# Both score passes of a head as pairs of matmuls on two 64-row halves of the array

**Profile.** How to read it: one execution, slowest core, us unless ns; L and a number is a source line. 1 busy time by engine, 2 the same in 40 slices (tenths; PEclk the granted TensorE clock), 3 DMA queues, 4 the chain that set the end, 5 groups by cost and what they waited for, 6 DMA issues and landing times.

```text
span 190.4 us, 4824 instructions; the slowest of 8 cores (186.7 to 190.4 us)
## 1 busy us (share of the span) xinstructions
PE 173.5 (91%) x1687; PEld 99.5 (52%) x1687; DVE 165.6 (87%) x458; ACT 138.2 (73%) x212; POOL 128.2 (67%) x141
## 2 busy tenths in 40 slices
PE   3977957998998999999999999999999999988993
PEld 3842744786863444655455456545544444434563
DVE  6696657899899999899989998999999999989823
ACT  4679570322237898879887988888889898998931
POOL 8409029394369968677976888698979989980000
PEclk9999996699999999999999999999999999999999
DMA  5995075839940526151525245251605510000001
GB/s 103 290 278 214 19 196 51 311 115 222 242 142 13 146 76 175 31 176 25 177 41 162 47 155 135 67 156 60 173 32 183 134 70 4 0 4 0 5 0 55
DMA packets 7930, 21.36 MB, mean 112 GB/s; under 512 B 1406, under 2 KB 3458, under 8 KB 7778
## 3 DMA queue, kind: packets, MB, share of 16 engines
q1 hardware_dynamic: 7362, 20.74, 40.4%
q10 hardware_dynamic: 544, 0.31, 0.5%
HBM read 18.95 MB, written 1.64 MB: 108 GB/s over the span
## 4 chain that ended last, share of the span: by engine, by line
PE 65%; DVE 17%; DMA 7%; issue 5%; ACT 3%; SPq 1%; ACTq 0%; DVEq 0%
PE ps L717 14%; PE ps L677 12%; PE ps L702 12%; DVE biased_s L917 9%; PE ps L264 8%; PE ps L203 4%; PE ps L205 4%; PE ps L204 4%; DMA x_keys<-x_k 3%; DVE z L934 3%; DMA ks<-parts_k 2%; PE ps L615 2%; PE ps L759 1%; PE ps L635 1%; DVE weighted L272 1%
## 5 line engine op out<-in xcount | busy, mean ns | idle before, releaser
L591 POOL TENSOR_TENSOR z<-st,bias 128x512 f32<-128x512 f32 x70 | 88.4, 1282 | 16.9 <-ACT st L1055 16.9
L917 DVE CUSTOM_DVE_ANT_0 biased_s<-ps,bias 128x512 f32<-128x512 f32 x128 | 82.7, 685 | 7.1 <-PE ps L677 6.4
L1062 ACT ACTIVATE pT<-z 128x1024 f32<-128x1024 f32 x64 | 67.2, 1059 | 0.3
L1055 ACT COPY st<-ps 128x512 f32<-128x512 f32 x70 | 39.7, 588 | 16.0 <-PE ps L702 14.7
L677 PE MATMUL ps<-ks,qs 72*128 72x512 bf16 x128 | 41.5, 390 | 5.3 <-DMA ks<-parts_k 2.7
L717 PE MATMUL ps<-pT,vu 128*32 128x128 f32 x1024 | 41.0, 278 | 0.9 <-ACT oT L1037 0.9
L934 DVE TENSOR_TENSOR z<-ps,bias 128x512 f32<-128x512 f32 x58 | 38.6, 685 | 1.4 <-PE ps L702 1.2
L702 PE MATMUL ps<-qs,ks 98*128 98x512 bf16 x128 | 38.7, 384 | 0.9 <-DMA qs<-mT 0.7
L717 PEld LDWEIGHTS ps<-pT,vu 128*32 128x32 f32 x1024 | 24.3, 109 | 22.3 <-issue 20.1
L677 PEld LDWEIGHTS ps<-ks,qs 72*128 72x128 bf16 x128 | 11.5, 100 | 20.5 <-DVE negmax L917 11.5
L237 ACT ACTIVATE th<-ps 128x512 f32<-128x512 f32 x16 | 9.5, 595 | 16.9 <-PE ps L205 16.9
(11 more groups left out here) (113 smaller groups left out, 164.5 us busy)
## 6 DMA issues: line engine op xcount, KB each, us to landing
bias<-bias_rel SPq DMA_DIRECT2D x16, 704.0 KB, 6.4
bias<-w1T SPq DMA_DIRECT2D x4, 512.0 KB, 9.9
ks<-k_parts SPq DMA_DIRECT2D x14, 144.0 KB
w2s<-w2T SPq DMA_DIRECT2D x1, 1024.0 KB, 15.0
qs<-q_parts SPq DMA_DIRECT2D x14, 72.0 KB
k_parts<-parts_k SPq DMA_DIRECT2D x1, 768.0 KB, 7.4
q_parts<-parts_q SPq DMA_DIRECT2D x3, 128.0 KB, 7.0
ks<-parts_k SPq DMA_DIRECT2D x6, 48.0 KB
```

The lines of the kernel that those rows point to most:

```text
L591: nc.gpsimd.tensor_tensor(z[:, k % Z_BUF, n, :], st[:, at % ST_BUF, :], bias[:, (k // QT) % BIAS_BUF, off:off + Q], ALU.add).then_inc(s_ga, 1)
L917: nc.vector.tensor_tensor_reduce(biased_s[:, n, :], ps[:, n, :], bias[:, h % BIAS_BUF, off:off + 512], -1.0, HIGHEST, ALU.add, ALU.min, ne ...
L1055: nc.scalar.copy(st[:, at % ST_BUF, :], ps[:, key_bank(i // 2) + i % 2, :]).then_inc(s_mvd, 1)
L1062: nc.scalar.activation(pT[:, k % PT_BUF, :, :], z[:, k % Z_BUF, :, :], ACT.Exp).then_inc(s_e, 1)
```

**Timings so far.**

| | before |
|---|---|
| median (3 runs) | 192.48 us (191.67 to 192.99) |
| the profiled execution, time | 192.22 us |
| its span (slowest core; all: 186.7 to 190.4) | 190.4 us |
| TensorE busy | 173.5 us (91%) |
| VectorE busy | 165.6 us (87%) |
| ScalarE busy | 138.2 us (73%) |
| GpSimd busy | 128.2 us (67%) |
| chain that ended last | PE 65%, DVE 17%, DMA 7%, issue 5%, ACT 3% |
| `scores` matmuls, 72 rows x 512 columns, 128 of them | 41.5 us busy, 390 ns each |
| `key_scores` matmuls, 98 rows x 512 columns, 128 of them | 38.7 us busy, 384 ns each |
| maxima on VectorE, 128 of them | 82.7 us busy, 685 ns each; idle before them 7.1 us, 6.4 of it released by `scores` |
| granted TensorE clock, in 40 slices | nine tenths or more but for two slices of 0.6 from 28.6 to 38 us |

**Reference program.**

```python
xn = layernorm(x)                                  # x: (4, 1024, 128)
k, v, q = split(xn @ w_in, 3)                      # 16 heads of 8 columns
scores = einsum('bhqd,bhkd->bhqk', q, k) / sqrt(8)
scores = scores + tisa_bias(amplitudes, sharpness, offsets, s)   # (16, 1024, 1024)
attn = softmax(scores) @ v                         # -> (b, s, 128)
a, g = split(attn @ w_gate + b_gate, 2)
attention = a * sigmoid(g)
# experts on the same xn: 8 experts, top 2, 128 -> 2*256 -> 128
h = einsum('td,eid->tei', xn, w1);  y = h[..., 256:] * silu(h[..., :256])
experts = einsum('tei,ehi,te->th', y, w2, combine)
result = x + attention + experts
```

**Patch.**

- The two matmuls of each pass take a half of the array each (rows 0 to 63 and 64 to 127, by `tile_position`). They may then be in the array together.
- A half holds 48 rows in place of 72: of the nine products of parts the three smallest are left out (kept are part 1 of the queries with parts 1 to 3 of the keys, part 2 with 1 and 2, part 3 with 1). With the two rows of the maximum it is 50, and the zero padding is gone.
- Each half holds its own copy of the query rows, and its own 512 keys in `ks`. The second pass takes key tiles t and t + 4 in step t, not 2t and 2t + 1.
- Both waits of a pair stand ahead of its first matmul, in `scores` and in `key_scores`.
- The rows go through DRAM in their repeated form (`q_rows`, `k_rows`), and the first two heads' rows are loaded from SBUF by more DMAs, half of the key loads of head 0 and half of the loads of head 1 issued by ScalarE.
- The row maximum goes into the query rows by two DMAs for every head; before, heads 0, 1 and 15 had a copy by ScalarE from PSUM.
- The rows of ones are written once at the start by VectorE.

```diff
@@ -37,8 +37,10 @@
     NPART = 3
     RB = REL // 512
     MPART = 2
-    KC = NPART * NPART * HD
-    RPART = KC // NPART
+    HALF = P // 2
+    SHARE = (3, 2, 1)
+    ROW0 = (0, 3 * HD, 5 * HD)
+    KC = sum(SHARE) * HD
     VC = COL_TILE
     ROWS = 5
     BIAS_BUF = 5
...
@@ -51,8 +53,8 @@
     SCALE = 1.0 / float(HD) ** 0.5
     HIGHEST = 3.0e38
-    q_parts = nc.dram_tensor("q_parts", (H, NPART, HD, Q), BF16).ap()
-    k_parts = nc.dram_tensor("k_parts", (H, HD, NPART, S), BF16).ap()
+    q_rows = nc.dram_tensor("q_rows", (H, KC, Q), BF16).ap()
+    k_rows = nc.dram_tensor("k_rows", (H, KC, S), BF16).ap()
     bias_dram = nc.dram_tensor("bias_rel", (HCOL, REL), F32).ap()
     with ExitStack() as ctx:
...
@@ -176,22 +177,28 @@
         s_bs0 = sem("bias_of_first_head_stored")
         s_wh = [sem(f"w1_high_done{e}") for e in range(E)]
         s_wl = sem("w1_rest_done")
-        s_one = sem("ones_rows_ready")
         s_rl = [sem(f"rows_loaded{i}") for i in range(ROWS)]
-        MR = slice(3 * COL_TILE, 3 * COL_TILE + MPART)
-        PAD = P // 2
-
         def rows_count(h):
-            return 32 * (h // ROWS + 1) + (32 * (NPART - 1) if h % ROWS < 2 else 0)
+            return 64 * (h // ROWS + 1) + (64 * (NPART - 1) if h % ROWS < 2 else 0)
         def load_rows(sp, h):
-            qsrc = bass.AP(q_parts.tensor, h * NPART * HD * Q, [[Q, NPART * HD], [0, NPART], [1, Q]])
-            ksrc = bass.AP(k_parts.tensor, h * NPART * HD * S, [[0, NPART], [S, NPART * HD], [1, S]])
-            sp.dma_start(qs[0:KC, h % ROWS, :], qsrc).then_inc(s_rl[h % ROWS], 16)
-            sp.dma_start(ks[0:KC, h % ROWS, :], ksrc).then_inc(s_rl[h % ROWS], 16)
+            for n in range(2):
+                rows = slice(n * HALF, n * HALF + KC)
+                sp.dma_start(qs[rows, h % ROWS, :], q_rows[h]).then_inc(s_rl[h % ROWS], 16)
+                sp.dma_start(ks[rows, h % ROWS, :], k_rows[h, :, n * S // 2:(n + 1) * S // 2]).then_inc(s_rl[h % ROWS], 16)
+
+        def load_direct_q(eng, h, m, n):
+            first = n * HALF + ROW0[m]
+            eng.dma_start(qs[first:first + SHARE[m] * HD, h, :],
+                          part(0, m)[h * HD:(h + 1) * HD].unsqueeze(1).to_broadcast([HD, SHARE[m], Q])).then_inc(s_rl[h], 16)
+
+        def load_direct_k(eng, h, m, n):
+            first = n * HALF + ROW0[m]
+            eng.dma_start(ks[first:first + SHARE[m] * HD, h, :],
+                          parts_k[h * HD:(h + 1) * HD, 0:SHARE[m], n * S // 2:(n + 1) * S // 2]).then_inc(s_rl[h], 16)
         def load_bias(sp, h):
             src = bass.AP(bias_dram.tensor, h * REL, [[1, P], [1, BW]])
...
@@ -397,6 +400,9 @@
             return k - 1 if k < FOUR else k - 2
+        def key_tile(t, n):
+            return t + QT * n
+
         def is_step(k):
             return 0 <= k < STEPS
...
@@ -446,16 +452,16 @@
                         part_n = bias_h[n * HCOL + heads.start:n * HCOL + heads.stop, :]
                         sp.dma_start(dst[:, n, :], part_n).then_inc(done, 16)
-                def load_direct_q(h, m):
-                    sp.dma_start(qs[m * RPART:(m + 1) * RPART, h, :],
-                                 part(0, m)[h * HD:(h + 1) * HD].unsqueeze(1).to_broadcast([HD, NPART, Q])).then_inc(s_rl[h], 16)
-
-                def load_direct_k(h, m):
-                    sp.dma_start(ks[m * RPART:(m + 1) * RPART, h, :],
-                                 parts_k[h * HD:(h + 1) * HD, :, :]).then_inc(s_rl[h], 16)
-
                 def store_q(m):
-                    sp.dma_start(q_parts.rearrange("h n d t -> n h d t")[m], part(0, m)).then_inc(s_pst, 16)
+                    dst = bass.AP(q_rows.tensor, (2 * KC + ROW0[m]) * Q,
+                                  [[KC * Q, H - 2], [SHARE[m] * Q, HD], [Q, SHARE[m]], [1, Q]])
+                    src = part(0, m)[2 * HD:P, :].unsqueeze(1).to_broadcast([P - 2 * HD, SHARE[m], Q])
+                    sp.dma_start(dst, src).then_inc(s_pst, 16)
+
+                def store_k(m):
+                    dst = bass.AP(k_rows.tensor, (2 * KC + ROW0[m]) * S,
+                                  [[KC * S, H - 2], [SHARE[m] * S, HD], [S, SHARE[m]], [1, S]])
+                    sp.dma_start(dst, parts_k[2 * HD:P, 0:SHARE[m], :]).then_inc(s_pst, 16)
                 sp.dma_start(x_own[:, :, :], x_q).then_inc(s_x[0], 16)
                 sp.dma_start(x_keys[:, 0:4, :], x_k[:, 0:4, :]).then_inc(s_x[1], 16)
...
@@ -465,37 +471,43 @@
                     sp.dma_start(w1n[:, es, :], w1T[:, es, :]).then_inc(s_w1[i], 16)
                 sp.dma_start(w2s[:, :, :, :], w2T).then_inc(s_w2, 16)
-                sp.wait_ge(s_z, ROWS)
-                sp.wait_ge(s_zq, 1)
+                sp.wait_ge(s_one, 2)
                 sp.wait_ge(s_p1[0], 1)
-                load_direct_q(0, 0)
+                for n in range(2):
+                    load_direct_q(sp, 0, 0, n)
                 sp.wait_ge(s_p2, 1)
-                load_direct_q(0, 1)
+                for n in range(2):
+                    load_direct_q(sp, 0, 1, n)
                 sp.wait_ge(s_bc, 1)
                 store_bias(sp, slice(0, DIRECT_BIAS), s_bs0)
                 sp.wait_ge(s_p3, 1)
-                load_direct_q(0, 2)
+                for n in range(2):
+                    load_direct_q(sp, 0, 2, n)
+                for j in range(1, G):
+                    sp.wait_ge(s_p1[j], 1)
+                load_direct_k(sp, 0, 2, 0)
+                sp.wait_ge(s_p2, G)
+                load_direct_k(sp, 0, 1, 0)
+                sp.wait_ge(s_p3, G)
+                load_direct_k(sp, 0, 0, 0)
                 sp.wait_ge(s_bs0, 16 * RB)
                 load_bias(sp, 0)
-                sp.wait_ge(s_p3, G)
                 for m in range(NPART):
-                    load_direct_k(0, m)
-                for m in range(NPART):
-                    load_direct_k(1, m)
-                for m in range(NPART):
-                    load_direct_q(1, m)
+                    load_direct_q(sp, 1, m, 0)
+                    load_direct_k(sp, 1, m, 0)
                 load_bias(sp, 1)
-                sp.dma_start(k_parts.rearrange("h d n t -> (h d) n t"), parts_k[:, :, :]).then_inc(s_pst, 16)
                 for m in range(NPART):
                     store_q(m)
+                    store_k(m)
                 store_bias(sp, slice(DIRECT_BIAS, HCOL), s_bst)
                 def load_max(h):
                     sp.wait_ge(s_mc, h + 1)
                     if h >= ROWS:
                         sp.wait_ge(s_t, 2 * QT * (h - ROWS + 1))
-                    sp.dma_start(qs[MR, h % ROWS, :].rearrange("n (t q) -> n t q", q=P),
-                                 mT[:, h % 2, :]).then_inc(s_mr[h % ROWS], 16)
+                    for n in range(2):
+                        sp.dma_start(qs[n * HALF + KC:n * HALF + KC + MPART, h % ROWS, :].rearrange("n (t q) -> n t q", q=P),
+                                     mT[:, h % 2, :]).then_inc(s_mr[h % ROWS], 16)
                 def load_first_bias(h):
                     sp.wait_ge(s_wl, min(E, (h - 1) * BW // (2 * I) + 1))
...
@@ -506,16 +518,14 @@
                         load_rows(sp, h + 1)
-                sp.wait_ge(s_pst, 16 * (NPART + 1))
+                sp.wait_ge(s_pst, 32 * NPART)
                 load_rows(sp, 2)
                 for h in range(2, BIAS_BUF - 1):
                     load_first_bias(h)
                 for k in range(LAST):
                     if (h := head_at(k, MAX_AT)) is not None:
-                        if not by_copy(h):
-                            load_max(h)
+                        load_max(h)
                         if h == 0:
-                            sp.wait_ge(s_mc, 1)
                             load_first_bias(BIAS_BUF - 1)
                             sp.dma_start(wg[:, :], w_gate).then_inc(s_late, 16)
                             for n in range(2):
...
@@ -669,38 +672,36 @@
                     h, t = divmod(k, QT)
                     if t == 0:
                         pe.wait_ge(s_rl[h % ROWS], rows_count(h))
+                    if k:
+                        pe.wait_ge(s_m, 2 * k)
+                    else:
+                        pe.wait_ge(s_vc, 1)
                     for n in range(2):
-                        if k:
-                            pe.wait_ge(s_m, 2 * k + n - 1)
-                        elif n == 1:
-                            pe.wait_ge(s_vc, 1)
-                        nc.tensor.matmul(ps[:, n, :], qs[0:KC, h % ROWS, t * P:(t + 1) * P],
-                                         ks[0:KC, h % ROWS, n * 512:(n + 1) * 512],
-                                         start=True, stop=True).then_inc(s_s, 1)
+                        nc.tensor.matmul(ps[:, n, :], qs[n * HALF:n * HALF + KC, h % ROWS, t * P:(t + 1) * P],
+                                         ks[n * HALF:n * HALF + KC, h % ROWS, :], start=True, stop=True,
+                                         tile_position=(n * HALF, 0)).then_inc(s_s, 1)
                 def key_scores(k):
```

(80 more changed lines are left out.)

**Predicted.** The prediction took TensorE and VectorE together to bound the steady stretch, busy 39.77 and 38.08 of 40 us. Its sum was 192.5 - 2 + 2 + 1.3 + 1 = 194.8 us, between 190 and 199 us.

**After the run.** The edit cost 6.8% of the run time.

| | before | after |
|---|---|---|
| median | 192.7 us (4 runs, 191.67 to 192.99) | 206.12 us (4 runs, 204.71 to 212.87) |
| ratio to before | | 1.068, 95% interval 1.059 to 1.077 |
| the profiled execution, time | 192.22 us | 206.88 us |
| its span (slowest core) | 190.4 us | 205.1 us |

A forecast was written before the change was run, and what follows sets the result against it.

The forecast's parts named there:

- -2 us for the paired passes: Score and transposed passes: two matmuls on two array halves save TensorE time, shortening VectorE's waits for scores; 2 us off.
- +2 for waits: Late heads, steps without an add after the second maximum: VectorE waits about 0.5 us, some five heads; plus 2 us.
- +1.3 for the start: Start: about five loads, 0.7 us each, precede the first bias load that the first maximum needs; plus 1.3 us.
- +1 for the drain: Drain: the last head's row maximum goes by two DMAs in place of a 0.58 us copy; plus 1 us.
- the term for the saved TensorE time: Paired passes: 2 us off; 5 us if shape changes cost next to nothing and VectorE runs at its floor.
- VectorE is near its floor in the steady stretch: Steady stretch: VectorE is busy 38.08 of 40 us, a floor at most about 5% below, some 6 us over it.
- the pair costs almost one matmul: Each pass: the second matmul, 0.22 us of TensorE before, should cost almost nothing on two halves of the array.
- changes of tile shape eat the saving where experts run: Steps with expert work: gaps like the known 0.40 and 0.20 us before weight loads leave little of the saving.

**Why the prediction was wrong.**

The prediction was 194.8 us, the sum of -2 us for the paired passes, +2 for waits, +1.3 for the start and +1 for the drain; measured were 206.1 us. The main cause of the outcome is none of these terms: TensorE ran at half of its clock for part of the time. The kernel works through 64 steps, and the stages below go by the starts of VectorE's row maxima, two per step. In the last 20 steps, which have no expert products, the granted clock fell from full to half (2.4 to 1.2 GHz) for 3.4 to 30.7 us, depending on the core. Those steps took 37.8 us on every core before, and 39.5 to 45.2 us after, 0.21 us more for each us at half clock. On the slowest core this is 6.4 of the 14.7 us by which its span grew. The failed step is the term for the saved TensorE time: it was counted as a gain of 2 us (5 us at best), and no price was put on an emptier array.

What showed it: with filler transposes in the late steps alone, the half clock between step 44 and the last maximum was gone on all eight cores (though the fillers cost as much as it, 44.1 us for the stage). With each matmul of a pair waiting only for its own bank, so that the same work kept TensorE busy for longer, it was gone on six cores and 3.4 us long on the other two; those steps took 37.1 us on the six, and the kernel 201.4 us. With both matmuls of a pass on the same half of the array, one after the other (which leaves out the scores of half of the keys), TensorE was busy 100% of the time and yet stayed at half clock for 215 to 232 us on four cores; the kernel took 304.6 us. With each pair issued twice, so that passes were as long but both halves worked, the clock was full from 40 us to the last maximum and the kernel took 212.7 and 213.9 us. These two kernels kept TensorE busy alike up to the place where the first one's clock fell, on all of its cores, at about 65 us (4.03 and 3.94 of 5 us just ahead of it). So the clock fell for want of work on the array, and how much of the array works counts beside how long TensorE is busy.

The Trainium skill, "TensorE: Matmul & The Clock Gate", in "Part 1: The HAM clock gate", says that the gate follows how busy TensorE has been recently and that idle time brings the low clock. Our late fall fits that only loosely, with TensorE busy 3.94 of 5 us and its longest pause from 145 us to the fall 0.74 us; the run on one half does not fit at all, since a fully busy engine kept the low clock, and the measurement decides.

The second place of the loss was not in the sum either: steps 8 to 16, where the row maximum of head 0 now goes by DMA, grew by 4.1 us on the slowest core. The prediction priced such a DMA for the last head and not for the first, where the DMA engines were about 90% busy with row and bias loads. From issue to use it took 7.1 us, and the transposed pass waited 2.4 us. With the rows of heads 3 and 4 loaded after that maximum, the wait was gone and those steps were 1.3 us shorter (median), the kernel 204.2 us. Most of the half clock there stayed, so the wait was not its only cause. In that kernel 3.4 us more of half clock cost 1.2 us in these steps, so for the 6.8 us on the slowest core of the changed kernel I estimate 2.4 us, which with the 1.3 us of the wait makes 3.7 of the 4.1 us. After the last maximum the slowest core had another 3.4 us at half clock and took 22.2 us, 1.5 us more than the cores without. Together half clock comes by these estimates to about 10 of the 14.7 us.

Point by point for the rest:

- That VectorE is near its floor in the steady stretch, so that little can be gained: right. The 28 steps from 16 to 44 went from 61.7 to 61.4 us though the score matmuls lost 11.8 us of TensorE time in them; VectorE was busy 58.3 us of them before and 58.7 us after. The 2 us taken off were too much; it was 0.4 us there, and 0.7 us in the last 20 steps once each matmul waited for its own bank and the clock held (37.1 against 37.8 us).
- That the pair costs almost one matmul: right, two take 0.39 us together, 0.60 us before.
- That changes of tile shape eat the saving where experts run: likely, but not shown by itself. Gaps of 0.23 us stand ahead of the full-array loads, and with each pair issued twice the middle steps took 6.8 us more than before with passes of the same length; the waits ahead of the pairs, which that kernel also has, left TensorE idle for 1.5 us of them. The Trainium skill, "TensorEngine Tiling (Array Packing)", "Key Properties", says that a switch of the tiling mode drains TensorE; by that rule, the trace agrees.
- That waits ahead of the pair cost 2 us in the late heads: about right as a direct cost. With a wait before each matmul the last 20 steps took 37.1 us, against 38.8 us to which the changed kernel's cores extrapolate at full clock. What was missed is that these waits also emptied TensorE, and so had a share in the half clock.
- That the start costs 1.3 us by the later bias load: too small, 2.9 us on the slowest core, 3.6 in the median. The wait of 4.77 us for the bias was there, but with the bias load issued first, only 0.7 us came back, as the key loads then landed late.
- That the drain costs 1 us by the last maximum's DMA: the wait was there, 1.30 us, but on cores at full clock the stage after the last maximum was 0.2 us shorter than before.

What remains open: why cores that run the same program stay at half clock for 3.4 us or for 30.7 us, why the late fall comes at 147 us on one and at 158 us on another, and what the other 2 to 3 us of the start come from.

**What to carry to other kernels.**

Where another engine is the floor, making TensorE cheaper helps little and can harm: it may leave the array so empty that the granted clock falls, and then TensorE is the bound at half speed (here 45.2 us for steps that took 37.8). Look for the stage where TensorE has least to do beside the thing that gets cheaper, and at the clock of every core, since the slowest one sets the time. And price a DMA that replaces a copy at each place where it occurs, with what the DMA engines have to do there, not only where it is easy to see.

**What the runs showed of the hardware.**

- A core can stay at half clock with TensorE 100% busy: 232 us on end with 48 or 50 rows at work in the passes, up to 30.7 us with both halves at work. The profile's busy time alone does not tell what the clock will be: with TensorE about 4.0 of 5 us busy in the same steps, the clock fell on eight of eight cores with one half at work in the score passes, and on none with both halves at work for as long.
- Equal programs on eight cores had half clock for 3.4 to 30.7 us in the same stage of one execution.
- Two matmuls of 512 columns on the two halves end within 0.39 us together (0.38 us for one). Where the shape changes, gaps of 0.20 to 0.42 us stand ahead of the weight loads; not all of that is lost, since matmuls run in part of it.
- Two DMAs of 2 KB, issued one behind the other while the DMA engines were 90% busy or more, were in use 7.1 us after the first was issued; for the last two heads, with the engines nearly idle, it took 2.3 us.
